# Reordering the entry of the down product and the first spin units of a sandwich layer on eight cores

**Profiler page.** One profiled execution on the slowest core, in us unless ns is written; L12 is line 12 of the kernel. 1 busy time (PEld: TensorE's weight loads), 2 busy tenths in 40 slices (PEclk: granted clock), 3 DMA queues, 4 the chain that ended last, 5 costly groups with the idle time before them and its releaser, 6 DMA issues.

```text
span 1094.5 us, 16395 instructions; the slowest of 8 cores (1092.9 to 1094.5 us)
## 1 busy us (share of the span) xinstructions
PE 1064.8 (97%) x4988; PEld 485.2 (44%) x4988; DVE 655.4 (60%) x1396; ACT 316.3 (29%) x565; POOL 280.8 (26%) x246
## 2 busy tenths in 40 slices
PE   5999999999999999999999999999999999799996
PEld 4444444444444444444444444444444444344443
DVE  6377504335555555555555777665666665887776
ACT  4434343222222222222222223333343333022222
POOL 4000000101111111111111204566555656225250
PEclk9999999999999999999999999999999999989999
DMA  9978999524344444444444562363432327534443
GB/s 218 206 190 204 203 163 167 114 39 87 87 87 87 87 87 87 87 87 87 87 87 87 108 114 40 40 97 52 56 48 40 40 40 106 106 105 126 113 120 116
DMA packets 173349, 112.23 MB, mean 103 GB/s; under 512 B 146512, under 2 KB 150608, under 8 KB 173264
## 3 DMA queue, kind: packets, MB, share of 16 engines
q1 hardware_dynamic: 151680, 64.77, 28.7%
q0 software_dynamic: 20288, 41.95, 21.8%
q10 hardware_dynamic: 1296, 4.46, 1.2%
HBM read 83.89 MB, written 16.78 MB: 92 GB/s over the span
## 4 chain that ended last, share of the span: by engine, by line
PE 90%; DVE 4%; issue 2%; DMA 1%; ACT 1%; ACTq 1%; POOL 0%; DVEq 0%; POOLq 0%
PE ps L693 20%; PE ps L799 20%; PE ps L712 19%; PE ps L676 13%; PE ps L874 7%; PE ps L870 5%; PE ps L795 3%; PE ps L663 2%; DMA wdT<-wdT 1%; DVE wdT L1492 1%; ACTq L883 0%; PE ps L614 0%; DVE h_act L1332 0%; DVE u_x L1325 0%; DVE st L1272 0%
## 5 line engine op out<-in xcount | busy, mean ns | idle before, releaser
L693 PE MATMUL ps<-s_FM,eT 128*128 128x512 bf16 x1024 | 223.6, 379 | 0.0
L712 PE MATMUL ps<-s_tok,pT 128*128 128x512 bf16 x1024 | 223.5, 379 | 0.0
L693 PEld LDWEIGHTS ps<-s_FM,eT 128*128 128x128 bf16 x1024 | 100.2, 98 | 120.8
L712 PEld LDWEIGHTS ps<-s_tok,pT 128*128 128x128 bf16 x1024 | 100.1, 98 | 120.9
L957 ACT ACTIVATE S_sb<-S_sb,nmx 128x1024 bf16<-128x1024 f32 x64 | 72.7, 1136 | 213.1 <-DVE nmx L1248 213.1
L1239 DVE TENSOR_SCALAR_CACHE_REDUCE S_sb<-ps 128x1024 f32<-128x1024 f32 x64 | 78.2, 1223 | 55.7 <-PE ps L693 52.0
L676 PE MATMUL ps<-xnT,wspT_sb 128*128 128x512 bf16 x448 | 97.3, 379 | 0.9 <-DVE xnT L1145 0.9
L1440 DVE TENSOR_TENSOR tmp<-tmp,ps 128x512 f32<-128x512 f32 x88 | 56.5, 684 | 57.9 <-POOL tmp L563 46.1
L799 PE MATMUL ps<-u_x,wraw 128*128 128x512 bf16 x352 | 90.0, 379 | 0.0
L799 PE MATMUL ps<-xn2T,wsum 128*128 128x512 bf16 x352 | 79.6, 379 | 0.0
L563 POOL TENSOR_TENSOR tmp<-tmp,tmp 128x512 f32<-128x512 f32 x44 | 62.5, 1450 | 50.7 <-ACT tmp L997 50.7
(11 more groups left out here) (137 smaller groups left out, 1334.7 us busy)
## 6 DMA issues: line engine op xcount, KB each, us to landing
xs<-x SPq DMA_DIRECT2D x24, 512.0 KB, 5.8
xr<-x POOLq DMA_DIRECT2D x16, 512.0 KB, 5.8
x_sc<-xr POOLq DMA_DIRECT2D x16, 512.0 KB, 3.1
x1b<-x_sc SPq DMA_DIRECT2D x16, 512.0 KB, 5.1
out<-ob SPq DMA_DIRECT2D x15, 512.0 KB, 4.9
wraw<-wg POOLq DMA_DIRECT2D x24, 256.0 KB, 6.7
wraw<-wu POOLq DMA_DIRECT2D x24, 256.0 KB, 7.8
wdT<-wdT POOLq DMA_DIRECT2D x12, 512.0 KB, 9.6
```

The lines of the kernel that those rows point to most:

```text
L693: mm = pe.matmul(bank(2 * slot + half), e_t[:, j, cols], s_FM[:, j, m0:m0 + 512], start=(j == 0), stop=(j == KC - 1))
L712: mm = pe.matmul(bank(pv_bank(t) + nb), pT[:, m, :], s_tok[:, m, nb * 512:(nb + 1) * 512], start=(m == 0), stop=(m == NT - 1))
```

**Starting point.**

| what | value |
|---|---|
| median of 3 runs | 1096.67 us (lowest 1096.53) |
| profiled execution, its time | 1096.06 us |
| its span on the slowest core | 1094.5 us |
| TensorE matmul (PE) busy | 1064.8 us, 97% of the span |
| chain that ended last, share by engine | PE 90%, VectorE (DVE) 4%, issue 2% |
| PE idle before L870 (products 3, 4, 1), ended by the weight sums of L1492 | 7.0 us |
| PE idle before the first transpose (L614), ended by the first normalised tile | 10.1 us |
| PE idle before the other transposes, ended by ACT xn L903 | 2.4 us, in two waits, the longest 1.5 |
| PE idle before L676, ended by DVE xnT L1145 | 0.9 us |

**Reference program.**

```python
x = x + _layernorm(attn(_layernorm(x), W_spin, b_spin, W_global, W_J, beta))
x = x + _layernorm(ffn(_layernorm(x), w_gate, w_up, w_down))

def attn(x, ...):                       # x (4, 4096, 1024) f32
    s = einsum('bni,oi->bno', x, W_spin) + b_spin
    global_influence = einsum(mean(s, 1), W_global)
    e = einsum('bnd,od->bno', s, W_J)
    local_field = softmax(e @ s.T / 32) @ s
    return tanh(beta * (s + global_influence + local_field))

def ffn(x, ...):                        # hidden 3072, weights int / 127
    h = silu(x @ wg.T) * (x @ wu.T)
    return h @ wd.T
```

**Patch.** In phase A the second unit is now (s, block 0, half 1), which uses the same tokens as the first; tiles 4 to 7 are transposed inside this second unit, into banks 0 to 3 that the first unit has left, and ScalarE's copies of tiles 4 and 6 move behind its evictions of the first unit. At the down entry the two GpSimd sums of round 0 (5 and 7) move to VectorE; all five activation sums of round 0 stand behind the last weight sums, and the layer norm of plain tile 1 moves into round 0, behind its two combines. ScalarE's copies of products 3, 4 and 1 of round 0 stand ahead of the norms of the plain tiles.

```diff
-PHASE_A = ([("s", 0, 0), ("s", 1, 0), ("s", 0, 1), ("s", 1, 1)]
+PHASE_A = ([("s", 0, 0), ("s", 0, 1), ("s", 1, 0), ("s", 1, 1)]
...
+        def h_sum_done(r, m):
+            if r == 0:
+                return v_as, {1: 1, 5: 2, 2: 3, 7: 4, 6: 5}[m]
+            if m in (5, 7):
+                return l_as, 2 * r - 1 + (m == 7)
+            return v_as, 3 * r + 2 + {1: 1, 2: 2, 6: 3}[m]
...
             def a_sum(r):
-                if r == 0:
-                    gp.wait_ge(p_k0, 1)
-                else:
-                    gp.wait_ge(p_d, dproduct_done(r - 1, 5))
+                gp.wait_ge(p_d, dproduct_done(r - 1, 5))
...
-            a_sum(0)
             for r in range(N_DPAIR):
...
             def tile_transposes(k):
                 pe.wait_ge(*scaled(k))
+                if k >= 4:
+                    pe.wait_ge(a_ev, k - 3)
                 for j in range(KC):
-                    tr = pe.transpose(tbank(k)[:, j * P:(j + 1) * P],
+                    tr = pe.transpose(tbank(k % 4)[:, j * P:(j + 1) * P],
...
-                        if pos == 0 and i in (1, 3, 6, 7):
-                            tile_transposes({1: 4, 3: 5, 6: 6, 7: 7}[i])
+                        if pos == 1 and i in (1, 2, 4, 5):
+                            tile_transposes({1: 4, 2: 5, 4: 6, 5: 7}[i])
...
-            xnT_copy(4)
             sqrt0(7)
             scale0(6)
-            xnT_copy(6)
             for pos, (kind, b, h) in enumerate(PHASE_A):
+                if pos == 1:
+                    xnT_copy(4)
+                    xnT_copy(6)
...
-            ln_sqrt(0)
             copy_3(0)
-            ln_out(0)
             copy_4(0)
-            ln_sqrt(1)
             copy_1(0)
-            ln_out(1)
+            for t in range(NPLAIN):
+                ln_sqrt(t)
+                ln_out(t)
...
-            h_sum(0, 1)
             for i in range(HALF // 2):
                 wd_sum(4, i)
+            for m in (1, 5, 2, 7, 6):
+                h_sum(0, m)
             ln3_plain(0)
-            h_sum(0, 2)
-            ln3_plain(1)
-            h_sum(0, 6)
             for r in range(N_DPAIR):
...
+                if r == 0:
+                    ln3_plain(1)
                 if r + 1 < N_DPAIR:
                     h_sum(r + 1, 1)
```

More of the change, by code:

```diff
@@ L595, in a_sum @@
                                  ).then_inc(l_as, 1)
-                gp.wait_ge(l_as, 2 * r + 1)
+                gp.wait_ge(*h_sum_done(r, 5))
                 gp.tensor_tensor(out=h_half(1, a), in0=h_half(1, a),
@@ L850, in pe_prog @@
                     elif m == 1:
-                        pe.wait_ge(v_as, 3 * r + 1)
+                        pe.wait_ge(*h_sum_done(r, 1))
                     elif m == 5:
                         pe.wait_ge(a_dc, 3 * r + 1)
-                        pe.wait_ge(l_as, 2 * r + 1)
+                        pe.wait_ge(*h_sum_done(r, 5))
                     elif m == 2:
                         pe.wait_ge(a_dc, 3 * r + 2)
-                        pe.wait_ge(v_as, 3 * r + 2)
+                        pe.wait_ge(*h_sum_done(r, 2))
                     elif m == 7:
                         pe.wait_ge(v_f, 2 * r + 1)
-                        pe.wait_ge(l_as, 2 * r + 2)
+                        pe.wait_ge(*h_sum_done(r, 7))
                     else:
                         pe.wait_ge(v_f, 2 * r + 2)
-                        pe.wait_ge(v_as, 3 * r + 3)
+                        pe.wait_ge(*h_sum_done(r, 6))
                     ho = h_operand(r, m)
@@ L891, in xnT_copy @@
                 s.copy(out=xnT[k // 4][:, :, (k % 4) * P:(k % 4 + 1) * P],
-                       in_=tbank(k).rearrange("p (j f) -> p j f", f=P)
+                       in_=tbank(k % 4).rearrange("p (j f) -> p j f", f=P)
                        ).then_inc(a_xnT, 1)
@@ L1496, in h_sum @@
                 a, b = NPLAIN + 2 * r, NPLAIN + 2 * r + 1
-                if r == 0 and m == 1:
+                if r == 0 and m in (1, 5):
                     v.wait_ge(p_k0, 1)
@@ L1501, in h_sum @@
                     v.wait_ge(p_dn, 2)
-                elif m != 6:
+                elif m in (1, 2):
                     v.wait_ge(p_d, dproduct_done(r - 1, m))
-                if m == 6:
-                    v.wait_ge(v_as, 3 * r + 2)
+                else:
+                    v.wait_ge(*h_sum_done(r, {6: 2, 7: 5}[m]))
                 in0, in1, alu = {
@@ L1508, in h_sum @@
                     2: (h_half(0, b), h_half(1, b), ALU.add),
-                    6: (h_half(0, b), h_half(0, a), ALU.subtract)}[m]
+                    5: (h_half(0, a), h_half(1, a), ALU.add),
+                    6: (h_half(0, b), h_half(0, a), ALU.subtract),
+                    7: (h_half(1, a), h_half(1, b), ALU.subtract)}[m]
                 v.tensor_tensor(out=h_operand(r, m), in0=in0, in1=in1, op=alu
```

**Effect.** Change in run time: -0.46%.

The changed kernel takes 1091.48 us (median of 5 runs, 1090.91 to 1092.14); the kernel before took 1097.28 us beside it. The ratio is 0.9954, 95% interval 0.9943 to 0.9966: about 5 us faster, clear of noise, and little more than half of the 9.5 us that were forecast. Ratios are taken over undisturbed executions, medians over all. The profiled execution took 1090.91 us and spans 1089.4 us.

A forecast was written before the change was run, and what follows sets the result against it. TensorE, busy 97% of the span, was taken to bound both places; 1096.7 - 7.5 (down entry) - 1.6 (start) = 1087.6 us, set at 1087.2 for some chance of an earlier load landing, range 1084 to 1091.

The forecast's parts named there:

- 3.2 us before product 3 are won: Down entry: TensorE's wait of about 3.2 us for weight sums before product 3 goes once GpSimd's sums leave.
- 2.5 us of lowered clock are won: Down entry: the thin stretch lowers TensorE's clock, losing about 2.5 us over 24 matmuls; all of it was counted as won.
- 1.8 us of product 4's wait are won: Down entry: of about 3.8 us that TensorE waits before product 4, some 2 us stay and 1.8 are won.
- The last weight load: Down entry: it may land near 947 us, so product 3's sums end near 947.7 and the other ten near 954.
- VectorE's slack takes the moved norm: Round 0: the layer norm moved there delays VectorE by under 4 us, which its slack there should take.
- 1.6 us at the start, if the second weight half lands by 28 us: Start, 20.0 to 31.2 us: of 1.7 us idle for late tiles about 1.6 go, if that half lands by 28 or so.

**Why the prediction was wrong.**

The forecast was 1087.2 us with a range of 1084 to 1091; measured were 1091.48, where the kernel before took 1097.28. The forecast counted 7.5 us at the down entry (3.2 of TensorE's wait before product 3, 1.8 of its wait before product 4, 2.5 of lowered clock behind the waits) and 1.6 us at the start. The direction and the place were right, the size was not. The main cause of the measured 5 us is the down entry: that part alone took 1091.7 us (ratio 0.9960), the part in phase A alone had a ratio of 0.9996. Inside the down entry the largest piece is that GpSimd's two activation sums no longer block VectorE's weight sums: with only those two put back on GpSimd the kernel took 1094.24 us, and product 3 waited 3.1 to 4.2 us again.

- **"3.2 us before product 3 are won": right.** The wait was 3.14 us on the slowest core and is gone (3.54 on the mean of the cores). The forecast named only the first of GpSimd's sums as running beside VectorE's six weight sums (942.34 to 951.63 us); in the trace before, the second does too:

```profile
945.32 3.35 POOL L597 TENSOR_TENSOR h_act<-h_act 128x1536 bf16<-128x1536 bf16 x1
```

- **"2.5 us of lowered clock are won": the step that failed.** The prediction let a wait of some 2 us stand before product 4 and still took the whole clock loss as won. The wait came out at 2.67 us, and behind it the granted clock fell again: 12 matmuls took 4.44 us on four of eight cores, the slowest among them, instead of 2.75. Of 8.05 us for products 4 and 1 before, 6.87 were left on the slowest core: 1.18 us won, not 2.5. This is the largest miss on the core that sets the time.
- **"1.8 us of product 4's wait are won": 1.14 on the slowest core, 0.4 on the mean.** The forecast read the 3.81 us before product 4 from one core; five of the eight waited only 2.1 to 2.5 us there before the change, and the mean went from 2.82 to 2.40. On the mean this is the largest miss, while the lowered clock gave 2.2 us: without their waits, the 84 matmuls from product 3 to round 1 took 21.32 us before and 19.14 after, and 18.29 on a core that keeps the full clock. The last weight load landed at about 946.7 us, as reckoned; on the slowest core it also held the plain products for 0.6 us, which the sum left out (on the mean they took 21.07 us in both kernels). Ten weight sums behind the sixth then took 6.3 us, while TensorE needed 2.75 for product 3. With the weight sums in another order, six instead of eleven between that load and product 4, no core waited before product 4 or lost its clock there, and the kernel took 1086.9 us. Of the 4.6 us between the two kernels the down entry gives 3.0 on the mean of the cores; the rest is a smaller spread of the cores and a start shorter by 0.6 us, which that order doesn't touch.
- **"VectorE's slack takes the moved norm": wrong by 1.0 us.** TensorE waits twice in round 1, 0.3 and 0.4 us, and the two products start 0.47 and 0.55 us later than without a wait. From round 1 to the end takes 118.3 us in all four kernels measured with the new down entry and 117.3 in the two without. The norm in question, that of plain tile 1, had moved into round 0. In the traces VectorE starts the last step of the norms of the tile pair behind it 7.6 us after round 1 starts instead of 6.1 (978.65 - 971.07 after, 983.13 - 977.07 before), and ScalarE's copy of product 4 stands behind that norm. Before, and then after:

```profile
983.13 1.28 DVE L1546 SCALAR_TENSOR_TENSOR ob<-ps,r,x1b 128x1024 f32<-128x1024 f32 x1
```

```profile
978.65 1.28 DVE L1556 SCALAR_TENSOR_TENSOR ob<-ps,r,x1b 128x1024 f32<-128x1024 f32 x1
...
981.90 2.75 PE L882 MATMUL ps<-wdT,h_act 128*128 128x512 bf16 x12 [0.31 <-DVE h_act L1520]
```

With two of VectorE's activation sums back on GpSimd this stretch still took 118.30 us, so those two are not the cause. No run put the norm back alone, so that it is the cause is read from the traces and not shown.
- **"1.6 us at the start, if the second weight half lands by 28 us": 0.5 on the slowest core, 0.7 on the mean.** The condition failed by a little, and it was too loose: on six cores the second half's first piece landed at 28.3 to 28.7 us, 0.5 to 1.3 us after TensorE was ready for it. The forecast also had no term for the first half: on the slowest core 0.7 of the 1.2 us of waits for spin weights came inside the first unit, on another core all 2.3. The core that waited for none took 29.7 us where 31.65 were the mean before.
- **The slowest core counts.** The cores spread from 1092.9 to 1094.5 us before and from 1085.7 to 1089.4 after, since product 4's wait (1.6 to 2.7 us) and the clock behind it differ by core: the down entry takes 40.6 to 44.4 us. The mean won 5.6 us, the slowest core 5.1.

With the pieces of the slowest core: -3.14 - 1.14 - 1.18 + 0.65 (plain products) = -4.81 for the down entry, -0.54 at the start and +0.90 in round 1. Another -0.69 before the first spin matmul is luck, no work of the change; together -5.1 us.

**What to carry to other kernels.**

Where a wait is only shortened, don't book the clock loss behind it as won: in this kernel it came back on four of eight cores (1.7 us each) and not on the others. Read a wait on all cores before it goes into a sum: here it was 3.8 us on three cores and 2.1 to 2.5 on five. When one blocker on a chain of small operations is taken away, look for the last input of that chain, here a load, and count what stands between it and the consumer; sums that don't need that input go ahead of it, those that the consumer doesn't need go behind. A stretch that hangs on a load's landing is to be reckoned by the latest core, not by the median.

**What the runs showed of the hardware.**

The same wait can be followed by either clock. In the changed kernel product 4 waited 2.67 us on cores 0, 1, 4 and 6; its 12 matmuls then took 4.44 us on cores 0, 1 and 6 (granted clock 0.61 on core 6) and 2.75 on core 4. Core 7 fell after 2.39 us, core 2 did not after 2.55. Cores 3 and 5 kept the full clock after 1.59 and 1.97 us. With the change at the down entry alone, two cores waited 2.67 us again: the 12 matmuls took 4.13 us on one and 2.75 on the other.

A weight sum on VectorE (128x1024, bf16) took 0.68 us alone and 3.4 to 3.6 us when it ran into an activation sum on GpSimd (128x1536, bf16, 3.1 to 3.6 us); it ended 0.55 us after GpSimd's. The same activation sum took 0.94 us on VectorE.
